# A gated mixture-of-experts block on one core: the opening reordered, one gather issued whole

## The chip, the core and the metric

One NeuronCore of a Trainium2 chip runs the whole program. Its engines are TensorE (PE), VectorE (DVE), ScalarE (ACT), GpSimd (POOL) and SyncE (SP), which here only issues DMAs. The metric is the time of one execution in microseconds of device time.

## The reference

Everything is float32. `x` is [32, 128, 128] (batch, position, feature), so 4096 tokens of 128 features.

```
x = x + tanh(g_xattn) * einsum('bsd,sod->bso', layernorm(x), ctx[itok])   # a 128x128 matrix per position
n = layernorm(x)
shared = relu(n @ sW1 + sb1) @ sW2 + sb2
logits = n @ router_W + router_b                  # 15 experts
probs  = softmax(logits);  cw = probs where among the top 3, else 0
routed = sum over e of cw[:, e] * (relu(n @ eW1[e] + eb1[e]) @ eW2[e] + eb2[e])
x = x + tanh(g_ffn) * (shared + routed)
```

`ctx` holds 32 matrices, and `itok` names one for each of the 128 positions. Every expert is computed for every token, and its gate then scales it.

## The kernel before

**Tiling.** The 128 positions fall into eight chunks (c = 0 to 7) of 16 positions, 512 tokens each. Within a chunk a loop runs over u = 0 to 15: u = 0 is the shared network and u = 1 to 15 are the experts. Each float32 product is made of three fast products, hi x hi, hi x lo and lo x hi, where hi is the value rounded to fp32r and lo is the rest. For each u, `first(c,u)` (L564) makes z = W1[u] x in three matmuls of 512 columns into one of four z banks; `scale(c,u)` (L1114, VectorE) takes max(z, -b1) times the expert's gate into t; `hi_t(c,u)` (L859, ScalarE) rounds t to t_hi; `low` (L412 on GpSimd, L1133 on VectorE) makes t_lo = t - t_hi; and `second(c,u)` (L601), which runs LAG = 5 steps behind, adds W2[u] t in three matmuls into `y_bank`. `dve_lo` (L79) lists the u whose low part VectorE makes. Since `scale` leaves out the bias b1 in the form above, `off_rows` holds one offset vector for each expert (b2 + W2 b1); the matmul `offsets_of(c)` (L629) adds gates times offsets to `y_bank`. The offsets are made once: `offsets` (L656) on TensorE from w2_raw and b1T, `split_offsets` (L1154) and `copy_offsets` (L1164) on VectorE, with `transpose_offsets` (L670) between.

**What prepares a chunk.** Statistics (`stats1`, `means1`), GpSimd's `rsqrt1`, `norm1` on ScalarE, `transpose_xn` and `copy_xnT` give the transposed normed x. `cross(c)` (L490) multiplies it by the 16 matrices of the chunk's positions, which must have been gathered. `add_cross` adds the result to x; then follow `stats2_of`, `means2`, `rsqrt2`, `norm2`, `transpose_xn2` (L514), `hi_x2` (L794) and `lo_x2` (L1039), which give x2_hi and x2_lo for `first` and for `router(c)` (L526). `shift_logits`, `top_three`, `exps`, `sum_exps` and `gates` give the gates of the chunk, `transpose_gates` (L550) and `copy_gates` (L806) put them in `gatesT`.

**Gates across partitions.** `scale` needs each gate row on all 128 partitions. `write_gates(c)` (L268) stores gatesT to DRAM, and `spread_gates(c, groups)` (L273) reads it back, broadcast, in five groups of experts (0 to 1, 2 to 3, 4 to 7, 8 to 10, 11 to 14). Only for experts 0 to 3 of chunk 0 is it done without DRAM, by `spread_directly(e)` (L616), a matmul with a selector into one of two banks, and `copy_spread(e)` (L841).

**Order of the work.** Nothing is scheduled at run time. Each engine runs a list written out by hand, in order; every dependence is a semaphore wait ahead of an instruction, and what stands behind a waiting instruction on its engine waits too. Inside the loop the tables `AB_1` to `B_USUAL` (L39 to L52) give the u at which each preparing step of a later chunk is done. The order on SP is (L314 to L334): gather 1, x of chunk 2, `write_gates(0)` and its spreads, x of chunk 3, gather 2, x of chunk 4, and then for c = 0, 1, ...

```
if 0 < c and c + 3 < NCHUNK: gather(c + 3, range(0, POS // 2))
if c > 0: store(c - 1)
write_gates(c + 1); spread_gates(c + 1, groups 0 to 3)
gather(c + 3, range(POS // 2 if c > 0 else 0, POS))
spread_gates(c + 1, group 4)
if c == 0: load_x of chunks 5, 6, 7
```

so that from chunk 4 on a gather of 16 matrices goes out in two halves. Copies of chunk 0's matrices ("picks", L901 and L1191) are not DMAs: VectorE makes 12 and ScalarE 4, scaled by tanh(g_xattn). The opening on TensorE is L686 to L704: transposes of the matrices, `x_first`, `cross_first`, filling transposes (`keep_awake`), `transpose_first`, `first_two` (L588, with the router of chunk 0), `first(0,2)` to `first(0,4)`, and the first spreads. ScalarE's is L887 to L923 and VectorE's L1170 to L1223. `w2_hi` is made by `hi_w2` on ScalarE, and its low parts by `lo_w2`.

Of the kernel before, what the change touches and what calls it, by code (L numbers as in the profile page):

```python
# [5 lines left out]
F32R = mybir.dt.float32r  # L6
# [9 lines left out]
def gated_moe_block(nc, x, itok, ctx_w, g_xattn, g_ffn, router_W, router_b, sW1, sb1, sW2, sb2,  # L16
# [50 lines left out]

    CTX_LOADS = 4
# [10 lines left out]
    def dve_lo(c):  # L79
        return [0, 5] if c == 0 else [11, 13, 15] if c == LAST else [1, 5, 9, 13]  # L80
# [20 lines left out]
    with ctx:  # L101
# [6 lines left out]
        def sem(name):  # L108
# [69 lines left out]
        direct_bank = [flip_bank, small_bank]  # L178
        OFF_COL, OFF_T_COL = 256, 384
# [44 lines left out]
        y_done, y_copied, y_transposed, out_ready = (sem(n) for n in  # L224
            ("y_done", "y_copied", "y_transposed", "out_ready"))
# [5 lines left out]
        def gates_bank(c):  # L231
            return small_bank if c == 0 else flip_bank if c == 1 else att_bank
# [17 lines left out]
        def _(sp):  # L250
# [41 lines left out]

            load_x(sp, 0, (0, 1))
# [29 lines left out]
            for c in range(NCHUNK):  # L323
                if 0 < c and c + 3 < NCHUNK:
                    gather(c + 3, range(0, POS // 2))
# [5 lines left out]
                if c + 3 < NCHUNK:  # L331
                    gather(c + 3, range(POS // 2 if c > 0 else 0, POS))
# [14 lines left out]
        def _(pool):  # L347
# [96 lines left out]
        def _(pe):  # L444
# [45 lines left out]
            def cross(c):  # L490

                pe.wait_ge(xnT_copied, c + 1)
                if c == 1:
                    pe.wait_ge(ctx_gathered[1], 16 * POS)
                    pe.wait_ge(first_added, 1)
# [18 lines left out]
            def transpose_xn2(c):  # L514
                if c == 1:
                    pe.wait_ge(direct_gate_copied, len(DIRECT_EXPERTS) - 1)
                else:
                    pe.wait_ge(xnT_copied, c + 1)
# [7 lines left out]
            def router(c):  # L526
# [9 lines left out]
                if c == 1:  # L536
                    pe.wait_ge(direct_gate_copied, len(DIRECT_EXPERTS))
                if c == 2:
# [11 lines left out]
            def transpose_gates(c):  # L550
# [3 lines left out]
                if c == 1:  # L554
                    pe.wait_ge(xnT_copied, 3)
                elif 0 < c < LAST:
# [44 lines left out]
            def second(c, u):  # L601

                n = u % T_SLOTS
                if c == 0 and u in (a for a, b in W2_LO_POOL):
# [5 lines left out]
                ends = c > 0 and u == NE - 1  # L610
# [18 lines left out]
            def offsets_of(c):  # L629


# [5 lines left out]
                mm = nc.tensor.matmul(y_bank[:, :], off_rows[:, :], gatesT_parts[c % 2][:, :], start=c > 0, stop=c == 0)  # L637
                if c == 0:
                    mm.then_inc(y_done, 1)
# [16 lines left out]
            def offsets(es):  # L656

                if es[0] == 0:
                    pe.wait_ge(w2_loaded[0], 32)
                    pe.wait_ge(w2_loaded[1], 16)  # L660
                    pe.wait_ge(logits_summed, 4)
                    nc.tensor.matmul(small_bank[:, OFF_COL:OFF_COL + NE], b2rows[:, :], ident[0:NE, 0:NE],
# [636 lines left out]
```

## Time and profile before

| what | value |
|---|---|
| time before, median of 3 runs | 259.78 us (257.49 to 262.1) |
| profiled execution | 257.55 us |
| its span | 255.8 us |
| mean granted clock of TensorE over the span | 0.981 of full |
| busy: TensorE, VectorE, GpSimd, ScalarE | 238.1, 185.1, 165.7, 138.8 us |

The profile is of one execution. Busy shares are shares of the span. A timeline row gives the start, the duration of a group of like instructions, the engine, the source line and the operation, and in brackets how long the engine stood idle before it and what released it; a row of several instructions is marked x2, x4 and so on. The granted clock is the share of full speed that the chip let TensorE have: 1.00 is 2.4 GHz and 0.50 is 1.2 GHz. A wait for several semaphores is put down to the event that the profile saw last.

### The profile page before, as it was taken

How to read it: one execution, taken by the hardware profiler on the slowest of the kernel's cores; microseconds unless marked ns; L12 is line 12 of the kernel's file. 1: busy time of each engine (PE TensorE's matmuls, PEld its weight loads, DVE VectorE, ACT ScalarE, POOL GpSimd, SP SyncE). 2: the span in 40 equal slices, each digit the busy share in tenths (PEclk: the TensorE clock that was granted, in tenths of full speed). 3: DMA queues.
4: the chain of work that ended last, by engine and by line, in shares of the span. 5: the costliest groups of instructions: out<-in, count | busy, mean ns of one | idle time of the engine just before them, and what ended most of it. 6: DMA issues, size and time to landing. Idle time of an engine off the chain costs nothing.

```text
span 255.8 us, 4813 instructions
## 1 busy us (share of the span) xinstructions
PE 238.1 (93%) x1349; PEld 189.7 (74%) x1349; DVE 185.1 (72%) x526; ACT 138.8 (54%) x264; POOL 165.7 (65%) x182
## 2 busy tenths in 40 slices
PE   7777896999989996999999999999999999999992
PEld 7755663788768885878887887788778888887881
DVE  3577489667677865896799778977797688745561
ACT  2265675555663784246844684387527653554431
POOL 2226389945985776559674967587648865797840
PEclk9998897999999999999999999999999999999997
DMA  6993279306975299318931794179306911690101
GB/s 187 287 309 93 81 275 314 104 19 220 335 261 141 78 318 374 92 47 316 375 90 47 269 377 137 33 224 368 127 9 166 424 64 32 215 410 8 41 1 41
DMA packets 30540, 46.73 MB, mean 183 GB/s; under 512 B 4377, under 2 KB 23098, under 8 KB 28466
## 3 DMA queue, kind: packets, MB, share of 16 engines
q1 hardware_dynamic: 29936, 46.17, 54.1%
q10 hardware_dynamic: 578, 0.26, 0.5%
q8 instruction: 11, 0.18, 0.3%
q14 instruction: 15, 0.12, 0.1%
HBM read 36.73 MB, written 2.34 MB: 153 GB/s over the span
## 4 chain that ended last, share of the span: by engine, by line
PE 79%; DVE 6%; POOL 4%; DMA 3%; issue 3%; ACT 2%; SPq 1%; DVEq 0%; POOLq 0%; ACTq 0%
PE z L584 11%; PE y_bank L611 11%; PE y_bank L612 11%; PE y_bank L613 11%; PE z L586 11%; PE z L585 11%; DMA gates_all<-in_ctx 3%; PE att_bank L503 3%; PE flip_bank L467 1%; PE att_bank L560 1%; DVE t_all L1130 1%; PE small_bank L665 1%; PE small_bank L646 1%; POOL t_lo L417 1%; PE small_bank L546 1%
## 5 line engine op out<-in xcount | busy, mean ns | idle before, releaser
L417 POOL TENSOR_TENSOR t_lo<-t_all,t_hi 128x512 fp32r<-128x512 f32 x99 | 129.9, 1324 | 52.3 <-ACT t_hi L867 51.7
L867 ACT ACTIVATE t_hi<-t_all 128x512 fp32r<-128x512 f32 x128 | 78.9, 627 | 76.0 <-DVE t_all L1130 74.7
L1130 DVE SCALAR_TENSOR_TENSOR t_all<-z,neg_b1T,gates_all 128x512 f32<-128x512 f32 x120 | 87.8, 744 | 31.4 <-PE z L586 23.9
L584 PE MATMUL z<-x_hi,w_hi 128*128 128x512 f32 x126 | 53.7, 426 | 0.0
L611 PE MATMUL y_bank<-t_hi,w_hi 128*128 128x512 f32 x128 | 51.2, 400 | 2.4 <-POOL t_lo L417 2.2
L613 PE MATMUL y_bank<-t_lo,w_hi 128*128 128x512 f32 x128 | 51.0, 398 | 0.0
L612 PE MATMUL y_bank<-t_hi,w_lo 128*128 128x512 f32 x128 | 50.9, 398 | 0.0
L586 PE MATMUL z<-x_hi,w_lo 128*128 128x512 f32 x126 | 50.3, 399 | 0.0
L585 PE MATMUL z<-x_lo,w_hi 128*128 128x512 f32 x126 | 50.1, 397 | 0.0
L1139 DVE TENSOR_TENSOR t_lo<-t_all,t_hi 128x512 fp32r<-128x512 f32 x29 | 24.8, 856 | 9.1 <-ACT t_hi L867 9.1
L611 PEld LDWEIGHTS y_bank<-t_hi,w_hi 128*128 128x128 f32 x128 | 24.3, 190 | 8.7 <-ACT t_hi L867 2.6
L613 PEld LDWEIGHTS y_bank<-t_lo,w_hi 128*128 128x128 f32 x128 | 24.2, 189 | 5.7
L584 PEld LDWEIGHTS z<-x_hi,w_hi 128*128 128x128 f32 x126 | 24.2, 192 | 5.7 <-issue 1.2
L612 PEld LDWEIGHTS y_bank<-t_hi,w_lo 128*128 128x128 f32 x128 | 24.3, 190 | 5.6
L586 PEld LDWEIGHTS z<-x_hi,w_lo 128*128 128x128 f32 x126 | 24.0, 191 | 5.7
L585 PEld LDWEIGHTS z<-x_lo,w_hi 128*128 128x128 f32 x126 | 24.3, 193 | 4.0
L770 ACT ACTIVATE xn<-x_sb,shift,rstd 128x128 f32<-128x128 f32 x28 | 12.2, 483 | 5.1 <-POOL shift L398 5.1
L758 ACT ACTIVATE xn<-x_sb,shift,rstd 128x128 f32<-128x128 f32 x28 | 12.1, 482 | 1.6 <-POOL shift L376 1.5
L1043 DVE TENSOR_TENSOR x_lo<-flip_bank,x_hi 128x512 fp32r<-128x512 f32 x7 | 4.8, 690 | 7.6 <-ACT x_hi L799 7.6
L503 PE MATMUL att_bank<-ctx_of_pos,xnT 128*32 128x128 f32 x224 | 7.6, 275 | 2.1 <-issue 2.1
L369 POOL TENSOR_TENSOR rstd<-var_eps,minus_half 128x4 f32<-128x4 f32 x8 | 8.8, 1100 | 0.7
L503 PEld LDWEIGHTS att_bank<-ctx_of_pos,xnT 128*32 128x32 f32 x224 | 5.7, 109 | 4.4 <-issue 3.3
(149 smaller groups left out, 266.3 us busy)
## 6 DMA issues: line engine op xcount, KB each, us to landing
gates_all<-gates_scratch SPq DMA_DIRECT2D x16, 1024.0 KB, 7.2
ctx_of_pos<-ctxT SPq DMA_DIRECT2D x112, 64.0 KB, 3.6
gates_all<-gates_scratch SPq DMA_DIRECT2D x14, 512.0 KB, 4.9
gates_all<-gates_scratch SPq DMA_DIRECT2D x8, 768.0 KB, 8.9
gates_all<-in_ctx SPq DMA_DIRECT2D x4, 512.0 KB, 6.6
x_sb<-in_x SPq DMA_DIRECT2D x30, 64.0 KB, 3.2
out_dram<-out_sb SPq DMA_DIRECT2D x28, 64.0 KB, 1.7
x_sb<-in_L_ffn_eW SPq DMA_DIRECT2D x1, 512.0 KB, 5.3
```

Of the source, the lines that this page charges most:

```text
L417: pool.tensor_tensor(t_lo[n][:, :], t[n], t_hi[n][:, :].bitcast(F32), ALU.subtract).then_inc(t_lo_made_pool, 1)
L503: mm = nc.tensor.matmul(att_bank[32 * q:32 * q + 32, i * D:(i + 1) * D], xnT[:, i, 32 * q:32 * q + 32], ctx_of_pos[c % 2][:, TILES * q + i ...
L584: nc.tensor.matmul(zu, w1_hi[:, u, :], x2_hi[p][:, :], start=True, stop=False)
L585: nc.tensor.matmul(zu, w1_hi[:, u, :], x2_lo[p][:, :], start=False, stop=False)
L586: nc.tensor.matmul(zu, w1_lo[:, u, :], x2_hi[p][:, :], start=False, stop=True).then_inc(z_done, 1)
L611: nc.tensor.matmul(y_bank[:, :], w2_hi[:, u, :], t_hi[n][:, :], start=c == 0 and u == 0, stop=False)
L612: nc.tensor.matmul(y_bank[:, :], w2_lo[:, u, :], t_hi[n][:, :], start=False, stop=False)
L613: mm = nc.tensor.matmul(y_bank[:, :], w2_hi[:, u, :], t_lo[n][:, :], start=False, stop=ends)
L770: last = nc.scalar.activation(xn2[:, i, :], x_sb[:, c * TILES + i, :], ACT.Identity, bias=shift2[:, i:i + 1], scale=rstd2[:, i:i + 1])
L867: nc.scalar.activation(t_hi[n][:, :], t[n], ACT.Copy).then_inc(t_hi_made, 1)
L1130: nc.vector.scalar_tensor_tensor(t[n], z[u % Z_BANKS][:, :], neg_b1T[:, u:u + 1], gates_all[:, u - 1, :], ALU.max, ALU.mult).then_inc(t_re ...
L1139: nc.vector.tensor_tensor(t_lo[n][:, :], t[n], t_hi[n][:, :].bitcast(F32), ALU.subtract).then_inc(t_lo_made_dve, 1)
```

## The change

Seven edits in the order of the work, none in what is computed:

- Picks: VectorE makes 10 and ScalarE 6.
- VectorE: the router's parts are split before `norm_first(0)`, the biases copied between the two `norm_first`, and `stats1(1)`, `means1(1)` put behind `lo_first`.
- GpSimd: two of the w1 low parts go ahead of `rsqrt1(1)`.
- Offsets: all fifteen are summed in the opening, into `y_bank`, around `transpose_gates(0)`; they are split before the loop, transposed at u = 7 and copied at u = 8 of chunk 0, and `offsets_of(0)` runs at u = 13 of chunk 0. `y_done` goes.
- ScalarE: `hi_w2(0, 4)` and `hi_w2(4, 8)` stand before `exps(0)`; `norm1(1)` stands behind `hi_t(0, 0)`; the first spread copy stands behind `copy_xnT(1)`.
- VectorE: low part 3 of chunk 0 is made by VectorE (13 are left on GpSimd), `lo_w1(0)` stands before the loop, and `lo_w2(1)`, `lo_w2(2)` come at u = 4 and 7.
- SP: gather 4 goes out whole, ahead of `store(0)` and `write_gates(2)`.

The diff, cut to its core:

```diff
+    PICK_ACT = 10
-        return [0, 5] if c == 0 else [11, 13, 15] if c == LAST else [1, 5, 9, 13]
+        return [0, 3, 5] if c == 0 else [11, 13, 15] if c == LAST else [1, 5, 9, 13]
-        direct_bank = [flip_bank, small_bank]
+        direct_bank = [small_bank, flip_bank]
-            return small_bank if c == 0 else flip_bank if c == 1 else att_bank
+            return flip_bank if c == 1 else att_bank
@@ SP
                 if 0 < c and c + 3 < NCHUNK:
-                    gather(c + 3, range(0, POS // 2))
+                    gather(c + 3, range(0, GATHER_FIRST if c > 1 else POS))
...
-                if c + 3 < NCHUNK:
-                    gather(c + 3, range(POS // 2 if c > 0 else 0, POS))
+                if c != 1 and c + 3 < NCHUNK:
+                    gather(c + 3, range(GATHER_FIRST if c > 0 else 0, POS))
@@ GpSimd
+            for n in range(0, 2):
+                lo_w1(n)
             rsqrt1(1)
-            for n in range(0, 4):
+            for n in range(2, 4):
@@ TensorE: second, spread_directly, transpose_offsets
+                if c == 0 and u == 0:
+                    pe.wait_ge(off_parts, 1)
-                    pe.wait_ge(xnT_copied, 2)
+                    pe.wait_ge(logits_summed, 2)
                     pe.wait_ge(gatesT_parts_copied, 1)
                 elif e == 1:
-                    pe.wait_ge(gatesT_copied, 1)
+                    pe.wait_ge(xnT_copied, 2)
+                pe.wait_ge(direct_gate_copied, 3)
@@ TensorE: the opening
-            keep_awake(13, z[3])
-            transpose_first(0)
+            keep_awake(5, z[3])
             pe.wait_ge(biases_loaded, 64)
             nc.tensor.transpose(BIAS_BANK[:, 0:NE], b1rows[:, :], ident[0:NE, 0:NE]).then_inc(biases_transposed, 1)
+            keep_awake(7, z[3])
+            transpose_first(0)
...
             first(0, 3)
+            offsets(range(0, 5))
+            transpose_gates(0)
+            offsets(range(5, E))
             transpose_xn(1)
-            transpose_gates(0)
+            spread_directly(0)
             first(0, 4)
-            spread_directly(0)
             spread_directly(1)
@@ TensorE: the loop
-                    if c == 0 and 11 <= u <= 13:
-                        offsets(range(5 * (u - 11), 5 * (u - 10)))
-                    if c == 1 and u == LAG - 1:
+                    if c == 0 and u == 13:
                         offsets_of(0)
-                    if c == 1 and u == 0:
+                    if c == 0 and u == 7:
                         transpose_offsets()
@@ ScalarE: the opening
-            norm1(1, 0)
-            norm1(1, 1)
+            hi_w2(0, 4)
+            hi_w2(4, 8)
             exps(0)
             shared_t(0)
             hi_t(0, 0)
+            norm1(1, 0)
+            norm1(1, 1)
+            copy_gates(0)
             copy_xnT(1)
-            hi_w2(0, 4)
-            copy_gates(0)
+            copy_spread(0)
             copy_spread(1)
-            hi_w2(4, 8)
@@ VectorE: the opening (the router's split moves up ahead of norm_first(0))
             norm_first(0)
-            norm_first(1)
-            stats1(1)
-            means1(1)
...
+            norm_first(1)
             lo_first(0)
             lo_first(1)
+            stats1(1)
+            means1(1)
...
             lo_w2(0)
+            lo_w1(0)
+            split_offsets()
@@ VectorE: the loop
-                    if c == 0 and u == 15:
-                        split_offsets()
-                    if c == 1 and u == 2:
-                        copy_offsets()
                     if c == 0 and u == 4:
-                        lo_w1(0)
-                    if c == 0 and u == 7:
                         lo_w2(1)
-                    if c == 0 and u == 9:
+                    if c == 0 and u == 7:
                         lo_w2(2)
+                    if c == 0 and u == 8:
+                        copy_offsets()
```

## Rows read from the trace of the kernel before

**Rows 1.** The page's first part: busy us, share of the span, instructions of each engine
```profile
PE 238.1 (93%) x1349; PEld 189.7 (74%) x1349; DVE 185.1 (72%) x526; ACT 138.8 (54%) x264; POOL 165.7 (65%) x182
```

**Rows 2.** Busy time by stage, with the granted clock, DMA share, GB/s
```profile
37.00:55.00 18.00, 15.12 (x76) 11.29 (x75) 15.41 (x45) 9.86 (x22) 15.09 (x16) 0.91 0.56 179
...
115.00:145.00 30.00, 29.97 (x169) 24.13 (x168) 24.54 (x65) 18.56 (x38) 22.11 (x24) 1.00 0.61 209
```

**Rows 3.** TensorE's waits: us in total, times, longest
```profile
PE y_bank L611 <- POOL t_lo L417: 2.2, 1, 2.2
...
PE att_bank L503 <- issue: 2.1, 1, 2.1
...
PE y_bank L637 <- ACT y_sb L839: 1.4, 1, 1.4
```

**Rows 4.** Timeline of the opening: start us, us, engine, line, operation
```profile
14.11 2.44 DVE L1194 TENSOR_SCALAR ctx_of_pos<-ctxT,scales 128x128 f32 x12 [0.26 <-DVE ctxT L989]
...
19.92 0.87 DVE L967 BATCH_NORM_STATS2 bn<-x_sb 128x6 f32<-128x128 f32 x4
...
22.52 0.28 PE L544 MATMUL small_bank<-router_parts,x_hi 128*128 128x32 f32 x1 [0.74 <-DVE x_lo L1015]
```

**Rows 5.** Timeline of TensorE, the second block of five offsets
```profile
52.73 1.17 PE L665 MATMUL small_bank<-b1T,w_raw 128*128 128x1 f32 x10
```

**Rows 6.** Timeline of the opening's loop, all engines
```profile
26.98 0.69 DVE L1139 TENSOR_TENSOR t_lo<-t_all,t_hi 128x512 fp32r<-128x512 f32 x1
...
31.71 1.41 DVE L1130 SCALAR_TENSOR_TENSOR t_all<-z,neg_b1T,gates_all 128x512 f32<-128x512 f32 x2 [1.13 <-ACT gates_all L846]
...
35.95 1.06 ACT L885 ACTIVATE w_hi<-w_raw 128x1024 fp32r<-128x1024 f32 x1
...
39.96 1.33 DVE L1139 TENSOR_TENSOR t_lo<-t_all,t_hi 128x512 fp32r<-128x512 f32 x1
...
42.90 1.40 DVE L1130 SCALAR_TENSOR_TENSOR t_all<-z,neg_b1T,gates_all 128x512 f32<-128x512 f32 x2
...
44.21 0.86 ACT L770 ACTIVATE xn<-x_sb,shift,rstd 128x128 f32<-128x128 f32 x2
...
45.22 0.63 PE L523 MATMUL flip_bank<-ident,xn 128*128 128x128 f32 x4 [0.56 <-ACT xn L770]
```

**Rows 7.** Busy time of the two stretches around the 2.2 us hole
```profile
37.90:41.30 3.40, 1.23 (x6) 0.75 (x5) 3.40 (x9) 1.40 (x3) 3.17 (x5) 1.00 1.01 375
...
41.30:44.70 3.40, 3.36 (x9) 2.09 (x7) 3.40 (x9) 2.42 (x6) 3.15 (x4) 0.51 0.93 263
```

**Rows 8.** Timeline of SP's queue around chunks 1 and 2
```profile
56.17 0.36 SPq L271 DMA_DIRECT2D gates_scratch<-gatesT  x1
...
78.74 5.95 SPq L264 DMA_DIRECT2D ctx_of_pos<-ctxT  x8
...
85.62 1.74 SPq L289 DMA_DIRECT2D out_dram<-out_sb  x4
...
89.05 1.77 SPq L281 DMA_DIRECT2D gates_all<-gates_scratch  x4
...
91.71 5.11 SPq L264 DMA_DIRECT2D ctx_of_pos<-ctxT  x8
```

**Rows 9.** DMA issues and us to landing, windows 89.0 to 89.1 and 96.3 to 96.8
```profile
gates_all<-gates_scratch SPq DMA_DIRECT2D x1, 512.0 KB, 4.2
...
ctx_of_pos<-ctxT SPq DMA_DIRECT2D x1, 64.0 KB, 4.5
```

**Rows 10.** Timeline of VectorE and TensorE in chunk 2
```profile
93.35 0.75 DVE L1130 SCALAR_TENSOR_TENSOR t_all<-z,neg_b1T,gates_all 128x512 f32<-128x512 f32 x1 [1.94 <-ACT t_hi L867]
...
94.02 0.68 DVE L1043 TENSOR_TENSOR x_lo<-flip_bank,x_hi 128x512 fp32r<-128x512 f32 x1
...
95.96 0.18 PE L544 MATMUL small_bank<-router_parts,x_hi 128*128 128x32 f32 x1
...
100.89 1.08 PE L503 MATMUL att_bank<-ctx_of_pos,xnT 128*32 128x128 f32 x32 [2.07 <-issue]
```

More of the change, by code:

```diff
@@ L223, in gated_moe_block @@
             ("z_done", "t0_ready", "t_ready", "t_hi_made", "t_lo_made_pool", "t_lo_made_dve", "y_added"))
-        y_done, y_copied, y_transposed, out_ready = (sem(n) for n in
-            ("y_done", "y_copied", "y_transposed", "out_ready"))
+        y_copied, y_transposed, out_ready = (sem(n) for n in
+            ("y_copied", "y_transposed", "out_ready"))
         block = ctx.enter_context(nc.Block())
@@ L553, in transpose_gates @@
                 bank = gates_bank(c)
-                if c == 1:
+                if c == 0:
+                    pe.wait_ge(first_added, 1)
+                elif c == 1:
                     pe.wait_ge(xnT_copied, 3)
-                elif 0 < c < LAST:
+                elif c < LAST:
                     pe.wait_ge(x1_ready, c + 1)
@@ L609, in second @@
                 pe.wait_ge(t_lo_made_dve if on_dve(c, u) else t_lo_made_pool, lo_count(c, u, on_dve(c, u)))
-                ends = c > 0 and u == NE - 1
+                ends = u == NE - 1
                 nc.tensor.matmul(y_bank[:, :], w2_hi[:, u, :], t_hi[n][:, :], start=c == 0 and u == 0, stop=False)
@@ L636, in offsets_of @@
                 pe.wait_ge(gatesT_parts_copied, c + 1)
-                mm = nc.tensor.matmul(y_bank[:, :], off_rows[:, :], gatesT_parts[c % 2][:, :], start=c > 0, stop=c == 0)
-                if c == 0:
-                    mm.then_inc(y_done, 1)
+                nc.tensor.matmul(y_bank[:, :], off_rows[:, :], gatesT_parts[c % 2][:, :], start=c > 0, stop=False)
             def transpose_y(c):
@@ L671, in transpose_offsets @@
                 pe.wait_ge(off_parts, 1)
-                nc.tensor.transpose(small_bank[0:PARTS_ROWS, OFF_T_COL:OFF_T_COL + P],
+                pe.wait_ge(direct_gate_copied, 3)
+                nc.tensor.transpose(small_bank[0:PARTS_ROWS, 0:P],
                                     off_blocks[:, :, :].rearrange("p b e -> p (b e)")[:, 0:PARTS_ROWS], ident[:, :])\
@@ L902, in _ @@
             for i in range(TILES):
-                n = TILES * 3 + i
-                nc.scalar.activation(ctx_of_pos[0][:, n, :],
-                                     ctxT[:, bass.ds(at[i], 1), :].rearrange("p a o -> p (a o)"), ACT.Identity,
-                                     scale=scales[:, 0:1]).then_inc(picked_act, 1)
+                for n in range(i, POS, TILES):
+                    if n >= PICK_ACT:
+                        last = nc.scalar.activation(ctx_of_pos[0][:, n, :],
+                                                    ctxT[:, bass.ds(at[n - PICK_ACT], 1), :]
+                                                    .rearrange("p a o -> p (a o)"), ACT.Identity, scale=scales[:, 0:1])
+                last.then_inc(picked_act, 1)
             hi_w1(0, 4)
@@ L1157, in split_offsets @@
                 for b in (0, 2):
-                    last = nc.vector.tensor_copy(off_blocks[:, b, 0:NE].bitcast(F32R), small_bank[:, OFF_COL:OFF_COL + NE])
+                    last = nc.vector.tensor_copy(off_blocks[:, b, 0:NE].bitcast(F32R), y_bank[:, 0:NE])
                 last.then_inc(off_hi, 1)
                 dve.wait_ge(off_hi, 1)
-                nc.vector.tensor_tensor(off_blocks[:, 1, 0:NE].bitcast(F32R), small_bank[:, OFF_COL:OFF_COL + NE],
+                nc.vector.tensor_tensor(off_blocks[:, 1, 0:NE].bitcast(F32R), y_bank[:, 0:NE],
                                         off_blocks[:, 0, 0:NE], ALU.subtract).then_inc(off_parts, 1)
@@ L1191, in _ @@
             for i in range(TILES):
-                for q in range(3):
-                    n = TILES * q + i
+                for n in range(i, PICK_ACT, TILES):
                     last = nc.vector.tensor_scalar(ctx_of_pos[0][:, n, :],
@@ L1230, in _ @@
                         low(c, u - 1)
-                    if c == 0 and u == 15:
-                        split_offsets()
-                    if c == 1 and u == 2:
-                        copy_offsets()
-                    if c == 0 and u == 4:
-                        lo_w1(0)
-                    if c == 0 and u == 7:
-                        lo_w2(1)
-                    if c == 0 and u == 9:
-                        lo_w2(2)
+                    if c == 0 and u == 4:
+                        lo_w2(1)
+                    if c == 0 and u == 7:
+                        lo_w2(2)
+                    if c == 0 and u == 8:
+                        copy_offsets()
                     for f, at in plan(c):
```

34 lines of the change are left out of this document (13 added, 21 removed).

## The prediction, made before the changed kernel ran

> **What bounds the kernel now.** I read the page's head first, then busy time by stage, then TensorE's waits, and only then timelines of single stretches. TensorE is busy 238.1 us, 93% of the span [rows 1]. By stage it has 30 us of work in 30 from 115 us on, but 15.12 in the 18 us of the opening's loop [rows 2]. So only what shortens TensorE's idle or slow time, or takes work off it, can reach the end. The waits name three holes above a microsecond after the first loads: 2.2 us for a low part from GpSimd, 2.1 us "issue" before a cross product, and 1.4 us for the copy of y [rows 3]. The timeline puts the 2.07 us before `cross(4)` at 100.89 [rows 10], which needs chunk 4's gather; that gather's last copy went out near 96.3 (91.71 + 5.11 less one spacing, [rows 8]) and took 4.5 us to land [rows 9], which fits. The hole at 38.7 costs twice: right behind it TensorE's granted clock stood at 0.51 for 3.4 us, the lower of its levels (1.2 instead of 2.4 GHz), worth (1 - 0.51) x 3.4 = 1.7 us [rows 7].
>
> **Picks.** VectorE makes twelve picks in 2.44 us, 0.20 each [rows 4]; ten end 0.41 earlier. ScalarE takes two more, and their partners on VectorE end no earlier than they do, so I take 0.4, bounds 0 and 0.4.
>
> **Low parts before statistics.** `stats1(1)` and `means1(1)` stood from 19.92 to 21.2 between the norm and `lo_first`; TensorE then waited for the low parts and began the router at 22.52 [rows 4]. With them behind, I get the second low part at 21.1 and, after TensorE's two first matmuls, the router at 21.4: 1.1 earlier. Gates are then done at 25.9 instead of 27.1. `low(0,0)`, `lo_w2(0)`, `lo_w1(0)` and the offsets' split fit before the first `scale`. Cost: chunk 1's norm comes later; its readers are `transpose_xn(1)` and `cross(1)`, which now also stand behind the offsets.
>
> **Offsets.** The fifteen one-column products take 1.17 us for each five, about 3.5 us of TensorE [rows 5], at most; they stand at u = 11 to 13. Now they run where TensorE would wait for the gates; ten of the fifteen lie between `transpose_gates(0)` and `transpose_xn(1)`, some 2.1 us, so the latter ends at 29.3, ScalarE copies xnT until 30.0, and only then, in order, the first spread gate (0.6). The first `scale` starts at 30.7 against 31.71 [rows 6]: 1.0 gained, not 1.1 + 3.5. The offsets' transpose and their product for chunk 0, two matmuls, just change place.
>
> **Low part 3 on VectorE.** It removes the 2.2 us wait for GpSimd [rows 3]. But VectorE is busy 6.80 of 6.80 us from 37.9 to 44.7 [rows 7], and what frees TensorE at u = 9 is not GpSimd: `transpose_xn2(1)` at 45.22 waited for the ScalarE norm at 44.21, which stands behind t_hi(0,8), which waits for the `scale` pair at 42.90 [rows 6]. Before that `scale` VectorE now has low(0,3) in place of `lo_w1`, and `lo_w2(2)` in addition (about 0.7); low(0,3) waits about 0.5 for ScalarE, which is in the 1.06 us split of w2. Against that stand the 1.0 of the start, and perhaps 0.6 if low(0,5), 1.33 us in the row against 0.69 for its uncontended like, is not held. Sum: -1.0 + 0.7 + 0.5 - 0.5 = -0.3 us at 45.2, bounds -1 and +0.5. TensorE gets there sooner and waits longer, some 4 us instead of 0.6.
>
> The row shows a VectorE low part of the same shape taking 1.33 us at 39.96, where the like of it at 26.98 took 0.69 [rows 6]. The Trainium skill, GPSIMD Engine Reference, section 8 (Key points), says that GpSimd shares its SBUF interfaces with VectorE and that the two contend when a VectorE instruction has two SBUF inputs, as this one has; that speaks against moving one more there. By the rule alone low(0,3) would take up to 1.3 us and the point 45.2 would come 0.6 us later.
> Of the two durations in [rows 6] I take the short one for low(0,3), because GpSimd is in `rsqrt2(1)` then, operations of four columns.
>
> **Edits costed at nothing.** Two w1 low parts ahead of `rsqrt1(1)` and half of w2's rounding ahead of `exps(0)` fill the time in which GpSimd and ScalarE would wait for the statistics and for the router at 22.52 [rows 4]; without that cover each costs its own length once, under 1.3 us, on the gates. The biases' copy stands in VectorE's wait for the second rstd.
>
> **What the loop then gives.** If the chain to the gates of chunk 1 stays (-0.3), TensorE, free of offsets, waits for it at `transpose_gates(1)` and gains on everything behind: about 1.6 us by `first(0,14)` (its third offsets block, 1.17, and the wait for the second), 1.9 with the moved transpose. But `write_gates(1)` on SP, at 56.17 [rows 8], hangs on that chain and gains only S = 0.3. If TensorE's 4 us of idle lets the clock fall as at 41.3 [rows 7], the router of chunk 1 comes 1.2 later and S is about -0.9.
>
> **Chunk 4's gather whole.** From `write_gates(1)` on, SP issues nearly without pause: spreads, gather 3, twelve loads, half of gather 4 until 84.69, then a 0.9 us wait, the stores at 85.62, `write_gates(2)`, `spread_gates(2)` at 89.05, the other half at 91.71 (5.11 us, plus its register loads) [rows 8]. The whole gather ends at 89.9 (84.69 and 5.11) to 90.4 (with 0.6 more of register loads). Queued behind it are the stores, the gates' write and all their spreads: the first spread goes out at 93.4 instead of 89.05, 4.3 late. It lands 4.2 us after issue [rows 9]: 97.6. Who waits: before, `scale(2,1)` started at 93.35 after 1.94 us of idle, 0.1 behind the landing (89.05 + 4.2; the row names a ScalarE copy, which was the last event its profile saw), so this had no slack at all; `lo_x2(3)` stands behind it on VectorE (94.02, 0.68), and TensorE's router(3), nominally at 95.96, needs that [rows 10]. After: scale 97.7, low parts 98.4 to 99.05, router(3) at 99.05. That is 3.1 later than before, and the 2.07 us before `cross(4)` go. TensorE arrives at this router some 1.9 us sooner than before and idles about 4.7 us, so all that the opening saved on it is spent there.
>
> **Sum.** +3.1 - 2.07 - S. With S = 0.3: +0.7. After a longer idle than the one at 38.7 I expect the same fall of the clock: +1.7. Together +2.4. The profiled execution took 257.55 us (span 255.8 and 1.8 around it), so 260.0 for such a one; the median shown is 259.78, 2.2 above it, and the forecast on that scale is 262.2. The copy of y (1.4) keeps its place: ScalarE still does `hi_x2(2)` and a norm ahead of it, and it waited for `transpose_xn2(2)`, not for the offsets.
>
> **Rivals.**
> A, the forecast: the gather's cost falls on the gates, +2.4; with S from -1.3 to +0.8 and the clock's price 0 to 1.7, +0.2 to +4.1, 260.0 to 263.9. For it: the row at 93.35 has no slack. Chance 0.54.
> B, faster: SP's chain keeps ahead. Each microsecond that `write_gates(1)` comes earlier takes one off router(3); from 1.0 on the sum is a gain without a clock loss, and from about 5 the wait is gone and 1.9 + 2.07 = 4.0 us are won: 255.8. It needs the chain of waits through VectorE at u = 5 to 9 to shorten, for instance since the clock no longer falls at 41, or copies to issue faster than in [rows 8]. Against it: VectorE is full there. Halfway (S = 3, -2.1) gives 257.7. Chance 0.22.
> C, hidden on both sides: the 0.7 without any clock loss and S about 0.5, nothing to measure: 260.2. Chance 0.12.
> D, slower by more than the forecast: one mechanism, TensorE's clock after empty stretches. The one-column offsets and the wait before `transpose_xn2(1)` each leave it thin; if the clock falls at 28, at 45 and again at 99, the first delays the first `scale` by 1.3, the second the router by 1.2 (S = -2.2), and the third costs 1.7: 3.1 - 2.07 + 2.2 + 1.7 = +4.9, and 1.7 more if the last lasts twice as long: 264.7 to 266.4. It decides where TensorE idles for over about 2 us, since the 2.2 at 38.7 sufficed [rows 3, 7]. Chance 0.12.
>
> **Numbers.** 262.2; A's own range is 260.0 to 263.9. With half of B and most of D inside, 8 in 10: 256.7 to 265.2. A measurement of this kernel tells about 2% (5.2 us) from no change. Faster than 254.6 takes all of B and more: 0.05; slower than 265.0 is D's greater part and A's edge: 0.11; within, 0.84.
>
> **What would show it.** Right: the second write of gates about 4 us later against the one before it on SP; `scale(2,1)` starting at the landing of the first spread near 97.5; TensorE idle some 4 us before router(3), released by VectorE's low part; no wait before `cross(4)`; no wait for GpSimd at u = 8, but a long one before `transpose_xn2(1)`; the first `scale` near 30.7; the offsets at 25 to 29. Wrong: router(3) without a wait, or `write_gates(1)` more than 1 us earlier than 56.2; then B. A first `scale` later than 31.7 or a low clock at 28 would be D.

## The result and the profile after

The changed kernel took 264.66 us (median of 4 runs, 262.91 to 267.56) against 258.63 us before (4 runs on the same chip): a ratio of 1.0235, 95% interval 1.0148 to 1.0322. It is slower by some 6 us; I had forecast 262.2, +2.4. Every ratio here and below compares only executions within 1.5% of the fastest of their kernel, so it is not the quotient of the two medians, and the one profiled below (267.56 us, mean clock 0.947 where the others of this kernel had 0.965 to 0.973) is slower than that. I therefore build only on what the profiles of other variants show as well.

The page's head of the changed kernel, and the granted clock in forty slices of 6.6 us:

```profile
span 265.8 us, 4813 instructions
...
PE 244.6 (92%) x1348; PEld 195.3 (73%) x1348; DVE 186.3 (70%) x525; ACT 139.1 (52%) x266; POOL 163.5 (62%) x181
...
PEclk9999579779999996699999999999999999999999
```

The span grew by 10.0 us (265.8 - 255.8). TensorE is busy 6.5 us longer than in [rows 1] with one matmul fewer, so most of the loss is the same work done slowly. There are three dips, in slices 5 and 6 (26 to 40 us), 8 and 9 (46 to 60) and 16 and 17 (100 to 113).

TensorE's waits after (us in total, times, longest), which answer to [rows 3]:

```profile
PE small_bank L546 <- issue: 6.8, 1, 6.8
PE flip_bank L527 <- ACT xn L775: 3.7, 1, 3.7
...
PE y_bank L642 <- ACT y_sb L838: 1.3, 1, 1.3
```

The 2.2 us for GpSimd's low part and the 2.1 before `cross(4)` are gone. In their place stand 3.7 before `transpose_xn2(1)` and 6.8 before router(3).

SP's queue, which answers to [rows 8]:

```profile
60.13 0.36 SPq L272 DMA_DIRECT2D gates_scratch<-gatesT  x1
63.51 1.78 SPq L282 DMA_DIRECT2D gates_all<-gates_scratch  x4
...
84.47 11.30 SPq L265 DMA_DIRECT2D ctx_of_pos<-ctxT  x16
95.82 1.99 SPq L290 DMA_DIRECT2D out_dram<-out_sb  x4
97.85 0.46 SPq L272 DMA_DIRECT2D gates_scratch<-gatesT  x1
99.48 2.58 SPq L282 DMA_DIRECT2D gates_all<-gates_scratch  x5
```

and what waited for it, on VectorE and TensorE, against [rows 10]:

```profile
103.73 0.75 DVE L1132 SCALAR_TENSOR_TENSOR t_all<-z,neg_b1T,gates_all 128x512 f32<-128x512 f32 x1 [10.06 <-DMA gates_all<-gates_scratch]
104.40 0.68 DVE L1045 TENSOR_TENSOR x_lo<-flip_bank,x_hi 128x512 fp32r<-128x512 f32 x1
...
105.18 0.37 PE L546 MATMUL small_bank<-router_parts,x_hi 128*128 128x32 f32 x1 [6.79 <-issue]
...
110.49 1.49 PE L507 MATMUL att_bank<-ctx_of_pos,xnT 128*32 128x128 f32 x32
```

The order of events is the one forecast: whole gather, late spread, scale at its landing (99.48 + 4.2), low part, router. But all of it stands 6.1 us later than I had it, because `write_gates(1)` went out at 60.13 and not at 55.9, and its spreads followed 3.38 us later instead of 1.53. "Issue" names nothing; the two VectorE rows above it give the cause.

The opening after, against [rows 4 to 6]:

```profile
24.29 1.27 PE L668 MATMUL y_bank<-b1T,w_raw 128*128 128x1 f32 x10
...
25.61 0.22 DVE L1105 TENSOR_TENSOR gates_tok<-gates_tok 128x60 fp32r<-128x60 f32 x1
...
26.69 4.26 PE L668 MATMUL y_bank<-b1T,w_raw 128*128 128x1 f32 x20
...
30.81 1.09 PE L471 MATMUL flip_bank<-ident,xn 128*128 128x128 f32 x4
...
31.94 0.60 ACT L785 ACTIVATE xnT<-flip_bank 128x512 f32<-128x512 f32 x1 [3.81 <-PE flip_bank L471]
...
33.15 0.75 DVE L1132 SCALAR_TENSOR_TENSOR t_all<-z,neg_b1T,gates_all 128x512 f32<-128x512 f32 x1 [1.70 <-ACT gates_all L845]
...
48.84 0.63 PE L527 MATMUL flip_bank<-ident,xn 128*128 128x128 f32 x4 [3.71 <-ACT xn L775]
```

The gates are ready at 25.8, as forecast. The clock is low already in the transposes of the gates just behind them (4 in 1.00 us at 25.89, where e1, e4, e6 and e8, the other kernels with this opening, have 0.65). The ten products that follow take 4.26 us instead of 2.1, ScalarE waits 3.81 us for `transpose_xn(1)`, and the first `scale`, in order behind that copy, starts at 33.15. Busy time by stage shows why (TensorE's busy us and count stand first, its granted clock is third from the end):

```profile
24.00:26.00 2.00, 1.67 (x14) 1.56 (x14) 1.90 (x6) 1.95 (x5) 1.26 (x3) 1.00 0.34 98
26.00:31.00 5.00, 5.00 (x25) 5.00 (x26) 2.71 (x4) 1.18 (x2) 3.96 (x4) 0.50 0.38 98
31.00:36.00 5.00, 5.00 (x42) 3.58 (x42) 1.95 (x6) 2.20 (x4) 0.73 (x1) 0.50 0.90 335
...
46.00:50.00 4.00, 1.16 (x7) 1.06 (x8) 2.09 (x4) 3.18 (x7) 3.77 (x6) 0.99 0.38 98
50.00:56.00 6.00, 6.00 (x20) 4.87 (x19) 4.03 (x22) 3.30 (x9) 3.62 (x3) 0.50 0.00 0
...
101.00:106.00 5.00, 0.82 (x4) 0.85 (x5) 2.27 (x4) 1.48 (x4) 0.00 (x0) 0.51 1.04 371
106.00:111.00 5.00, 5.00 (x27) 3.93 (x31) 3.36 (x14) 2.07 (x4) 2.52 (x2) 0.50 1.01 367
```

The lower level (1.2 GHz) holds over the ten offset products, behind the wait of 3.7 and from within that of 6.8. Neither of the first two places is new: in the kernel before the granted clock was 0.50 from 25 to 27.5, and 0.51 from 41.3 to 44.7 [rows 7]. What is new is what stands there. The `scale` at 38.67 waited 1.42 us for TensorE's products, where e5, with the old opening, has 0.85. My sum closes on this execution once two of its terms take the measured values: router(3) at 105.18 is 9.2 later than 95.96, less the 2.07 before `cross(4)`, plus 3.2 for the 6.4 us that TensorE then works at half clock (105.2 to 111.6): 10.3, against 10.0 in the time (267.56 - 257.55).

### The profile page after: what moved, and what is told of

It is laid out like the page before. It is cut to its first block, busy times and chain, and to the rows that moved or that the text cites. A ratio compares the mean times of both kernels' runs of the same rounds, so it can differ in the third digit from the quotient of the medians.

```text
span 265.8 us, 4813 instructions
## 1 busy us (share of the span) xinstructions
PE 244.6 (92%) x1348; PEld 195.3 (73%) x1348; DVE 186.3 (70%) x525; ACT 139.1 (52%) x266; POOL 163.5 (62%) x181
## 4 chain that ended last, share of the span: by engine, by line
PE 79%; issue 5%; POOL 4%; DVE 4%; DMA 3%; ACT 2%; SPq 1%; DVEq 0%; POOLq 0%; ACTq 0%
PE z L588 11%; PE y_bank L619 11%; PE y_bank L618 11%; PE y_bank L617 11%; PE z L590 10%; PE z L589 10%; DMA gates_all<-in_ctx 3%; PE att_bank L507 2%; POOL t_lo L419 2%; PE flip_bank L471 2%; PE att_bank L564 2%; PE y_bank L668 2%; PE small_bank L548 1%; PE small_bank L546 1%; PE small_bank L649 1%
## 5 line engine op out<-in xcount | busy, mean ns | idle before, releaser
L419 POOL TENSOR_TENSOR t_lo<-t_all,t_hi 128x512 fp32r<-128x512 f32 x98 | 127.5, 1313 | 67.5 <-ACT t_hi L866 66.9
L588 PE MATMUL z<-x_hi,w_hi 128*128 128x512 f32 x126 | 54.3, 431 | 0.0
L546 PE MATMUL small_bank<-router_parts,x_hi 128*128 128x32 f32 x32 | 7.9, 270 | 6.8 <-issue 6.8
L546 PEld LDWEIGHTS small_bank<-router_parts,x_hi 128*128 128x128 f32 x32 | 7.2, 225 | 7.7 <-issue 7.2
```

The source lines that it names most:

```text
L419: pool.tensor_tensor(t_lo[n][:, :], t[n], t_hi[n][:, :].bitcast(F32), ALU.subtract).then_inc(t_lo_made_pool, 1)
L546: nc.tensor.matmul(small_bank[:, i * 2 * NE:(i + 1) * 2 * NE], x2_hi[p][:, sl], router_parts[:, :, :].rearrange("p h e -> p (h e)"), start ...
L588: nc.tensor.matmul(zu, w1_hi[:, u, :], x2_hi[p][:, :], start=True, stop=False)
```

## The experiments

Ratios are to the kernel before, with 95% intervals. One base is compared with another by the difference of ratios, in points of 1%; its half-width, from the two intervals added as squares, is 0.6 to 1.2 points and stands in brackets. Most came out outside the band I had given, e3 and e4 below it and e1, e2, e5 to e8, e10 and e12 above it, but only e8 by more than its own half-width.

**The two halves of the change.** In e1 the changed kernel issues chunk 4's gather in halves again; e2 is the kernel before with that gather whole and nothing else.

```
e1:  gather(c + 3, range(0, GATHER_FIRST))                   # after, halves also for chunk 4
e2:  gather(c + 3, range(0, POS // 2 if c > 1 else POS))     # before
     ...
     if c != 1 and c + 3 < NCHUNK:
         gather(c + 3, range(POS // 2 if c > 0 else 0, POS))
```

> The changed kernel with chunk 4's gather again in two halves around the gates' write and spreads; all else of the change stays. Theory G (the whole gather holds the gates of chunk 2): the 6.8 us wait before router(3) and the slow clock behind it (half speed for about 10 us, some of it in the wait) go, but the second half is late for cross(4) by more than before, since SP runs 4 us later than before: about 4 to 5 us of wait there. 3 to 5 us faster than the changed kernel, ratio to before 1.005 to 1.012. Rival O (the opening alone made it slower, the gather is neutral): as slow as the changed kernel, ratio 1.02 or more.

Measured: 261.35 us, 1.0133 (1.0079 to 1.0187). The wait before router(3) is gone, and `cross(4)` waits 3.4 us for the second half.

> The kernel before with one edit: chunk 4's gather whole, ahead of store(0) and write_gates(2). Theory G: the first spread of chunk 2 goes out 4.3 to 4.8 us later, router(3) waits about 3.1 us, cross(4) no longer waits 2.1, and TensorE's clock may fall behind the wait (1.7): +1.0 to +2.7 us, ratio 1.004 to 1.011. Rival O: the wait is exchanged for nothing, -2.1 us, ratio 0.992.

Measured: 263.06 us, 1.0164 (1.0097 to 1.0231). The two costs, 1.3 and 1.6 per cent, add to about what the change costs (2.35), so each half seems to lose by itself. Not all of e2's loss is the gather's, though: its profiled execution is 5.73 us longer than that of before (263.28 against 257.55), and 2.73 of these are there at `write_gates(1)` (58.90 against 56.17), where the two kernels have done the same. The 3.0 that remain are near the 2.7 that I had for this half. Of e2, TensorE's largest wait, and SP's queue:

```profile
PE small_bank L544 <- issue: 3.0, 1, 3.0
```

```profile
58.90 0.36 SPq L271 DMA_DIRECT2D gates_scratch<-gatesT  x1
60.43 1.78 SPq L281 DMA_DIRECT2D gates_all<-gates_scratch  x4
...
81.55 11.20 SPq L264 DMA_DIRECT2D ctx_of_pos<-ctxT  x16
92.79 1.99 SPq L289 DMA_DIRECT2D out_dram<-out_sb  x4
94.83 0.46 SPq L271 DMA_DIRECT2D gates_scratch<-gatesT  x1
96.46 2.45 SPq L281 DMA_DIRECT2D gates_all<-gates_scratch  x5
```

From the write of chunk 1's gates to the first spread of chunk 2 it is 37.56 us, and 32.88 in [rows 8]: 4.7 late where I had 4.3. The wait of 3.0 before router(3) answers to my 3.1, and the third fall of the clock is here too: 0.50 from 104 to 107.

**Is it SP's queue?** e3 (on e2) and e4 (on the changed kernel) keep the gather whole and take eight x loads out of its way.

```
 if c == 0:
-    for later in range(X_EARLY + 1, NCHUNK):
+    load_x(sp, X_EARLY + 1)
+if c == 1:
+    for later in range(X_EARLY + 2, NCHUNK):
         load_x(sp, later)
```

> As the one-edit kernel with the gather whole, and the loads of x for chunks 6 and 7 (eight DMAs, 3.7 us of SP's queue) moved behind the gates' spreads of chunk 2. Theory G: what costs is SP's queue time ahead of the gates' write, so with 3.7 us taken out the spread is at most 1 us later than before and cross(4) does not wait: -1 to -2 us against before, ratio 0.992 to 0.996. If instead the gather's bytes in flight delay the spreads, the first scale of chunk 2 stays late and the ratio is 1.00 or more.

Measured: 256.89 us, 0.9903 (0.9845 to 0.9962).

> The changed kernel, gather whole as it is, with the same two x loads moved behind the spreads of chunk 2. Theory G: the wait before router(3) falls from 6.8 to about 3.1 us, and with it part of the slow clock: 3.7 to 5 us faster than the changed kernel, ratio to before 1.004 to 1.01. Rival O: no difference from the changed kernel.

Measured: 259.36 us, 0.9996 (0.9939 to 1.0053). The same move wins 2.6 (0.9) and 2.4 (1.0) points. That is 6.7 and 6.2 us, more than the 3.7 us of queue that it frees, and e3's profile is 4.59 us ahead of e2's already at `write_gates(1)`, which the move doesn't touch; its size is thus less sure than its direction. What it does on SP is plain from (d) below the table: the whole gather was harmful as queue time ahead of the gates, and with room behind it, its own gain (no wait before `cross(4)`) is left over. In e3 there is no wait before router(3) or `cross(4)`: its spreads start at 87.59.

e4 is 0.9 (0.8) points above e3: what the rest of the change costs with the queue out of the way. e5 to e12 look for it, all on e3 or e4.

**Low part 3 alone.** e5 is e3 with `dve_lo(0)` = [0, 3, 5]; e6 is e4 with it back at [0, 5].

> The kernel before with the whole gather and the late x loads (0.990 of before), plus one edit of the change: chunk 0's low part 3 on VectorE instead of GpSimd. Theory V (VectorE is what frees TensorE at u = 9): the wait for GpSimd at u = 8 (2.1 us) goes, the wait before transpose_xn2(1) grows by the same and by the 0.7 us that VectorE has more to do: 0 to 1 us slower than without the edit, ratio to before 0.990 to 0.994. Rival P (GpSimd is what holds the loop): 2 us faster, and 1.7 more if the clock then stays: ratio 0.976 to 0.983.

Measured: 258.90 us, 0.9982 (0.9913 to 1.0051).

> The changed kernel with the late x loads (1.000 of before), with low part 3 of chunk 0 back on GpSimd. Theory V: the wait of 3.7 us before transpose_xn2(1) shrinks, that point comes 0.7 us sooner or at the same time, and the total is 0 to 1 us lower, ratio 0.996 to 1.000. Rival P: 2 us slower, ratio 1.008.

Measured: 259.21 us, 1.0002 (0.9915 to 1.0089). e5 lost 0.8 (0.9) points against e3, which its half-width doesn't tell from nothing, and e6 won nothing. Of e5, its largest wait and the windows behind it:

```profile
PE flip_bank L525 <- ACT xn L772: 3.7, 1, 3.7
```

```profile
42.00:44.00 2.00, 0.00 (x0) 0.00 (x0) 2.00 (x5) 1.96 (x5) 1.77 (x4) 0.98 1.05 268
44.00:46.00 2.00, 1.12 (x5) 1.15 (x6) 1.25 (x1) 0.73 (x2) 2.00 (x2) 0.50 0.30 80
...
54.00:56.00 2.00, 2.00 (x8) 1.60 (x8) 1.02 (x2) 0.00 (x0) 0.75 (x1) 0.50 0.01 4
```

VectorE is busy throughout 42 to 44 and TensorE does nothing: the hole for GpSimd has become a longer one for the norm. The point behind it, counted from the first `scale`, moved by 0.1 us only (table below).

**Offsets alone.** e7 is e4 with the fifteen products, their split and their bank as before, the other edits kept; e8 is e4 with a 128-column transpose ahead of each of the ten products, to see whether a fuller TensorE keeps its clock.

```
e7:  if c == 0 and 11 <= u <= 13: offsets(range(5 * (u - 11), 5 * (u - 10)))
e8:  for e in range(5, E): keep_awake(1, flip_bank); offsets(range(e, e + 1))
```

> The changed kernel with the late x loads, the offsets' products, split, transpose and use back at their old places (u = 11 to 13 of chunk 0 and u = 0 to 4 of chunk 1); every other edit of the change stays. Theory C (the one-column products in the opening make the clock fall and hold back the first scale): no low clock between 26 and 36 us, first scale at 29.5 to 30 instead of 32.8, and 2 to 3 us faster than with the offsets early, ratio to before 0.988 to 0.992. Rival T (they save 3.5 us of TensorE in the loop, the loss is elsewhere): slower by 1 to 3 us than with them early, ratio 1.004 to 1.012.

Measured: 259.55 us, 0.9978 (0.9903 to 1.0054).

> The changed kernel with the late x loads, and one 128-column transpose of the identity (not used) ahead of each of the ten offset products behind transpose_gates(0), 0.13 us each. Theory C: TensorE does more columns there and the clock stays at 2.4 GHz or falls more seldom: the block takes about 3.4 us instead of 4.3 at half clock, the first scale comes up to 1.5 us sooner, 0.5 to 2 us faster, ratio 0.992 to 0.998. If the clock has nothing to do with the thin products: 1.3 us later first scale, ratio 1.003 to 1.006.

Measured: 259.96 us, 1.0090 (1.0032 to 1.0147). e7 brings the first `scale` from 32.80 to 29.13, and wins no time that can be measured. My theory said that without the products there would be no low clock between 26 and 36 us. There was one, behind a wait of 1.9 us for the gates:

```profile
24.00:26.00 2.00, 0.15 (x1) 0.00 (x0) 1.90 (x7) 2.00 (x5) 1.29 (x2) 1.00 0.34 99
26.00:28.00 2.00, 1.66 (x10) 1.35 (x11) 2.00 (x3) 1.33 (x4) 1.97 (x2) 0.75 0.34 98
28.00:30.00 2.00, 2.00 (x9) 1.16 (x11) 1.57 (x2) 1.07 (x3) 2.00 (x3) 0.50 0.48 118
```

So the clock falls in the opening without the products too. Early, they shorten the idle time before the gates to 0.3 us, it falls all the same, and they stand where it is low, on the way to the first `scale`. e8 shows the clock falling in the middle of the products, with TensorE busy all the time:

```profile
28.80 0.28 PE L670 MATMUL y_bank<-b1T,w_raw 128*128 128x1 f32 x2
28.95 0.35 PE L685 MATMUL flip_bank<-ident 128*128 128x128 f32 x1
29.09 0.43 PE L670 MATMUL y_bank<-b1T,w_raw 128*128 128x1 f32 x2
```

The fillers did not hold it, and added their own length: the first `scale` came at 33.86.

**Neither.** e9 is e7 with low part 3 on GpSimd as well: what remains of the change is the picks, the order of the opening, the split of w2 and the whole gather.

> The changed kernel with the late x loads, the offsets back in the loop and low part 3 back on GpSimd, so that of the opening only the orders, the picks and the w2 halves are left changed. Theory K (TensorE's clock is what the opening costs: the earlier first scale is real, but a long wait before transpose_xn2(1) makes the clock fall for 8 to 14 us): without the long wait as in the kernel before, and with the first scale at 29 instead of 30 to 31.7, ratio to before 0.980 to 0.992. If the new order itself costs: 0.998 or more.

Measured: 256.64 us, 0.982 (0.9732 to 0.9907), the lowest ratio of all. It rests on two of four executions (253.72 and 254.94 us; the others took 258.34 and 261.47), and by the median of all four e10 and e11, which ran beside it, are shorter (255.97 and 256.08). Against e7 that is 1.6 (1.2) points for low part 3, against e6 1.8 (1.2) for the offsets. Against e3, without the new order, 0.8 (1.0): not told apart, and the two profiled executions took 253.72 and 253.67 us.

**Filling the hole.** If low part 3 costs through the 3.7 us of idle and the clock behind, filling the hole should win the loss back. e10 (on e5) puts twelve 512-column products there whose result nothing reads; e11 (on e5) and e12 (on e7) move all fifteen offsets products there.

```
 if c == 0 and u == 9:
+    pe.wait_ge(x1_ready, 1)                                    # e10
+    for _ in range(12): nc.tensor.matmul(att_bank, w1_hi[:, 0, :], x2_hi[0], ...)
+    offsets(range(0, E))                                       # e11, e12
```

> Low part 3 on VectorE, gather whole, late x loads (0.998 of before, TensorE at 1.2 GHz from 44 to 58 us in its profile), plus twelve products of 512 columns into a free bank (not used) while TensorE waits before transpose_xn2(1), 2.8 us at full clock. Theory K: the clock stays, up to 6 us less in executions where it fell: ratio 0.978 to 0.985. Rival V (VectorE alone sets that part, the clock is hidden under it): no difference, 0.996 to 1.000.

Measured: 255.97 us, 0.9901 (0.9817 to 0.9984).

> The same low part 3 on VectorE, gather whole and late x loads, with all fifteen offset products (3.5 us) moved from u = 11 to 13 into the wait before transpose_xn2(1), and no fillers. TensorE has 3.5 us less in the loop: -2 us against the same kernel with them later, ratio 0.990, if TensorE bounds u = 11 to 15. Theory K: one-column products don't keep the clock, so it still falls; if VectorE's chain to the gates of chunk 1 bounds, ratio 0.998.

Measured: 256.08 us, 0.9894 (0.9835 to 0.9953).

> e7_offsets_in_loop (the change's picks and order, low part 3 on VectorE, gather whole, x of chunks 6 and 7 late) with all fifteen one-column offsets products moved from u = 11 to 13 into the wait of TensorE at u = 9, before transpose_xn2(1). My theory: the cost of low part 3 on VectorE is the wait of 3.7 us and the low clock behind it; with the offsets in that wait the wait row before transpose_xn2(1) is gone or under 0.5 us, the low clock behind it lasts under 4 us instead of about 12, and the time falls from e7's 0.998 by about what e11 won against e5 (0.9 points), to 0.985 to 0.991. Rival 1: the gains add to the order's own (e9 at 0.982), and it comes out below 0.980: then low part 3 on VectorE is worth something once its wait is filled. Rival 2: low part 3 costs through VectorE itself, and filling the wait wins nothing here: 0.995 to 1.0.

Measured: 257.20 us, 0.9939 (0.9895 to 0.9983). The fill won 0.8 (1.1) points in e10, 0.9 (0.9) in e11 and 0.4 (0.9) in e12, which came out above the band I had given. The mean of the three filled ratios is 0.9911 and of the two unfilled (e5, e7) 0.9980: 0.7 (0.6) points. The half-width is a little too small, since e5 and e7 share their runs of before, and e10 and e11 theirs, so this stands at the edge of what can be told. That a filled wait costs less than an idle one is likely, then, and why is not shown: e11 and e12 also take the products out of u = 11 to 13, and in both the clock fell behind the fill all the same. Nor is it all of the loss, if e9's ratio holds: e12 stays 1.2 (1.0) points above it. Of e12:

```profile
40.91 3.61 PE L671 MATMUL small_bank<-b1T,w_raw 128*128 128x1 f32 x30
44.38 1.09 PE L530 MATMUL flip_bank<-ident,xn 128*128 128x128 f32 x4
```

The thirty records of one-column products fill the wait exactly (0.12 us each, full clock), and the transposes behind them are at half speed (1.09 against 0.63) all the same. In e10, with wide products, they were not; its clock fell later (last section):

```profile
39.74 2.96 PE L730 MATMUL att_bank<-x_hi,w_hi 128*128 128x512 f32 x12
43.63 0.63 PE L525 MATMUL flip_bank<-ident,xn 128*128 128x128 f32 x4 [0.94 <-ACT xn L776]
```

**All profiles side by side.** Us from the start; "wait" is TensorE's, ahead of `transpose_xn2(1)`.

| kernel | write_gates(0) | first scale | transpose_xn2(1), wait | write_gates(1) | spreads of 1 | spreads of 2 |
|---|---|---|---|---|---|---|
| before | 30.98 | 31.71 | 45.22, 0.56 | 56.17 | 57.70 | 89.05 |
| after | 28.73 | 33.15 | 48.84, 3.71 | 60.13 | 63.51 | 99.48 |
| e1 | 28.56 | 30.93 | 46.11, 3.72 | 57.56 | 59.11 | 89.91 |
| e2 | 31.41 | 32.13 | 45.65, 1.02 | 58.90 | 60.43 | 96.46 |
| e3 | 29.13 | 29.86 | 43.38, 0.70 | 54.31 | 55.85 | 87.59 |
| e4 | 28.62 | 32.80 | 47.57, 3.72 | 59.04 | 61.83 | 93.36 |
| e5 | 30.52 | 31.25 | 44.88, 3.73 | 60.70 | 62.25 | 94.56 |
| e6 | 29.41 | 32.01 | 46.48, 0.76 | 56.98 | 59.98 | 92.49 |
| e7 | 28.35 | 29.13 | 45.47, 3.72 | 61.09 | 62.63 | 95.38 |
| e8 | 29.73 | 33.86 | 49.07, 3.72 | 60.52 | 62.60 | 94.13 |
| e9 | 28.49 | 29.41 | 43.70, 0.70 | 54.17 | 55.72 | 87.50 |
| e10 | 29.26 | 30.00 | 43.63, 0.94 | 55.61 | 58.01 | 90.10 |
| e11 | 30.25 | 30.98 | 44.58, none | 56.05 | 58.95 | 90.57 |
| e12 | 28.79 | 29.85 | 44.38, none | 55.75 | 57.29 | 89.19 |

Differences between its columns say more than single places, since even unchanged code starts up to 2.3 us apart. (a) From write_gates(0) to the first `scale`: 0.7 in the six kernels with the old opening, 0.8 to 1.1 in the three with the new opening and late offsets (e7, e9, e12), 2.4 to 4.4 in the five with early offsets. (b) From there to `transpose_xn2(1)`: 13.5 to 13.6 with the old opening, with or without low part 3; 14.3 and 14.5 with the new opening and that part on GpSimd (e9, e6); 14.5 to 16.3 with it on VectorE. (c) On to write_gates(1): 10.5 to 11.0 behind a wait under 0.8 us, 11.3 to 12.0 behind one of 3.7 or a filled one, 13.3 in e2 (wait 1.02), and over 15 in e5 and e7, whose profiled executions (260.29 and 260.73 us) are longer than their medians. (d) From the first spread of chunk 1 to that of chunk 2, which leaves the opening and the landing of the gates' write out: 31.4 before, 36.0 in both kernels with the whole gather and the early loads (e2 and after), 30.8 to 32.8 in the other eleven. This is what the gather does to the queue: 4.7 us, where I had 4.3.

## Why the prediction was right and where it was not

**The whole number.** The 264.66 lies inside my 8 in 10 (256.7 to 265.2), above the range of my forecast A (260.0 to 263.9), and partly by luck: the range hung on 259.78 for the kernel before, which now measured 258.63. The move was 6.0 us where I had 2.4.

**The whole gather: right.** Queue order, the 4 to 5 us that the second write of gates comes late against the one before it, the scale at the first spread's landing, the low part and router(3) behind it, and no wait before `cross(4)` are all in the rows, and in e2 by themselves. What that half costs (e2, +1.6%, about 4.2 us) is more than my 3.1 - 2.07 + 1.7 = 2.7, which is just within its interval (lower end 2.5 us).

**Low part 3: right on the wait; its price stays open.** GpSimd's wait went and TensorE idled 3.7 us, as forecast (some 4). low(0,3) took 0.69 us (at 41.07), the short one of the two durations, as I had taken it. I had counted the clock's fall there only as a condition, "if TensorE's 4 us of idle lets the clock fall", and left it out of S = 0.3. It fell at 44 to 50 us in each of the eight profiles that have this wait or its filling by one-column products. But it fell behind GpSimd's wait as well, at 39 to 43 us in before, e2, e3, e6 and e9, and in e1, e4 and e8 the lower level lasted some 3.4 us, as long as in [rows 7]. So one fall took another's place, and my term of 1.2 for it isn't borne out; by (c) the longer wait costs up to 1 us on to `write_gates(1)` in these. In the profile of the changed kernel it lasted some 7 us, as in e2's, and in e5's and e7's some 13; how often it does isn't known.

**The offsets: wrong, by the clock.** "Some 2.1 us" for ten products came from the row at full clock [rows 5]. At the lower clock they took 4.26, and `transpose_xn(1)` 1.09. In place of 1.0 gained at the first `scale`, 1.4 were lost. By (a), the way there from `write_gates(0)` is 1.6 to 3.7 us longer in every early-offsets profile than with the old opening. In e1, whose clock fell only towards 30, the same ten products took 2.29 us and the first `scale` started at 30.93, near my 30.7: at full clock the step was sized rightly, and even then it sits 1.6 us further behind `write_gates(0)`. That the clock would be low there could be read from the kernel before, whose granted clock was 0.50 from 25 to 27.5.

**The term that was mis-sized: S.** Forecast +0.3 (bounds -1.3 to +0.8), measured -4.0 in the one profile of the changed kernel against the one of before: 1.44 at the first `scale`, 2.18 on to `transpose_xn2(1)` (I had 14.2 from one to the other; it took 15.7), 0.34 behind. e1, e4 and e8 gave -1.4, -2.9 and -4.4. So its sign is sure enough and its size is not, since the code ahead of `write_gates(1)` unchanged gave places 4.6 us apart (below). Then 1.85 more for the slow landing of the gates' write. Nothing hid it: router(3) came later by all of it. TensorE's wait there grew less, to 6.8 from the 4.7 forecast, since TensorE had been held up itself.

**The rival that came.** What happened in the profiled execution is my D: the clock fell at 26, at 50 and at 101, each time pushing SP's chain or TensorE's work. e1, e4 and e8 have the first two falls, e2 the third. The median of 264.66 is at the lower edge of its 264.7 to 266.4; put on 259.78, as the forecast was, the measured +6.0 gives 265.8. I gave it 0.12 because I priced the clock at one place. The trace of before had shown a fall behind a hole of 2.2 us [rows 3, 7]; a change that makes two holes longer and puts the thinnest matmuls of the kernel on the chain deserved D as the likeliest. B fell by its own mark: `write_gates(1)` came no earlier in any profile with the whole change.

**Small slips in the sums.** 84.69 and 5.11 make 89.8 and not 89.9, A's upper end is +4.0 and not +4.1, and halfway to B is -2.0 and not -2.1; none of them moves the forecast.

**One profile as the zero line.** The code ahead of `write_gates(1)` is the same in before, e2 and e3, and it went out at 56.17, 58.90 and 54.31. I had read 56.17 as exact and argued over 0.3. Against the mean of the three, 56.5, S is -3.7 here and -1.1, -2.6 and -4.1 in e1, e4 and e8.

**Still open.** e9, e6 and e7 do not add: taking back one of the two edits wins 0 and 0.2 points from e4, taking back both 1.8 (1.0), on e9's two executions. Why either alone keeps the whole cost, if it does, isn't settled; e7's profile has the long low clock, e6's a slow landing of the gates' write (3.00 us) and a wait of 2.0 before router(3), which may be chance. Nor is shown what the new order and the picks bring.

## What to carry to other kernels

Before an instruction train is moved earlier in a hand-ordered queue, look at who stands behind it there: eight more copies ahead of one small, urgent write cost more than the wait they removed, and moving loads that nobody needed soon won 2.4 to 2.6 points. Price a wait on TensorE at its length plus the work that ran at half clock behind a like wait in the trace, at every place where the change makes one, and take off the falls that the kernel has there already. Take a place in the timeline from several profiles before arguing over less than 2 us of it.

## What the runs showed of the hardware

**The clock can fall while TensorE is busy.** In e8 it was busy 8.00 of 8.00 us from 28 to 36 (its last idle, 0.31 us, ended at 27.07) and the granted clock fell from 1.00 to 0.50 at about 29; in e12 it fell behind the 3.61 us of one-column products. In e10, with 512-column products in the same hole, it stood at 1.00 until 48 and fell after that, with TensorE busy throughout, so the wide fill put the fall off and did not prevent it (granted clock third from the end):

```profile
44.00:46.00 2.00, 1.94 (x12) 1.35 (x10) 1.08 (x3) 1.70 (x4) 2.00 (x2) 1.00 0.37 103
46.00:48.00 2.00, 2.00 (x14) 1.56 (x13) 1.33 (x8) 0.81 (x2) 2.00 (x3) 1.00 0.26 69
48.00:50.00 2.00, 2.00 (x13) 1.42 (x12) 1.97 (x11) 1.02 (x3) 0.87 (x1) 0.84 0.48 126
50.00:52.00 2.00, 2.00 (x8) 1.69 (x8) 1.90 (x7) 1.23 (x3) 0.90 (x1) 0.50 0.02 5
52.00:54.00 2.00, 2.00 (x14) 1.86 (x13) 1.41 (x3) 0.52 (x1) 0.42 (x1) 0.80 0.01 4
```

The Trainium skill, TensorE: Matmul & The Clock Gate, Part 4 (PE-mode transpose), says that transpose-mode matmuls don't count as busy for the clock in the same way. By that rule e8's fillers could not have helped, and they did not; but in the changed kernel the granted clock stood at 1.00 from 6 to 14 us, where TensorE did nothing but 128- and 256-column products with the identity, so the trace doesn't bear the rule out, and why e8's clock fell stays open.

**A one-column product takes as long as its weight load.** For the ten products (twenty records) of the changed kernel's second block TensorE's weight loads were busy 4.39 us and the products 4.26 us; a record takes 0.12 us at the upper clock and 0.21 at the lower. That the load is what sets this is likely, and no run varied it.

**A tiny write may land late.** Between the write of chunk 1's gates and its spreads, which wait for it, lie 1.53 to 1.55 us in eight of the fourteen profiles and 2.1 to 3.4 in the other six (after, e4, e6, e8, e10, e11). Nothing stands between the two on SP's queue, and the write's own row shows that it is the landing, 1.5 us after issue in before, e1 and e2, 2.1 to 3.0 in e4, e6, e8, e10 and e11, and 3.4 in the changed kernel (the last number is us from issue to landing):

```profile
gates_scratch<-gatesT SPq DMA_DIRECT2D x1, 30.0 KB, 3.4
```

The Trainium skill, Perfetto Trace Analysis, DMA Instruction — HWDGE (DVE, Sync), says that the semaphore's update waits until the data's write is confirmed, which can take surprisingly long when the target is HBM; the scratch tensor lies there, and these rows agree, though no run shows what the confirmation waited for.
